# A graph layer's main loop: 13 steps of twelve sub-blocks in place of 26 of six

**Profile.** One profiled execution on the slowest core, in us unless ns is written; L12 is line 12 of the kernel. 1 busy time (PEld: TensorE's weight loads), 2 busy tenths in 40 slices (PEclk: granted clock), 3 DMA queues, 4 the chain that ended last, 5 costly groups with the idle time before them and its releaser, 6 DMA issues.

```text
span 688.7 us, 22709 instructions
## 1 busy us (share of the span) xinstructions
PE 613.1 (89%) x7936; PEld 558.7 (81%) x7936; DVE 386.3 (56%) x1473; ACT 307.2 (45%) x444; POOL 463.6 (67%) x473
## 2 busy tenths in 40 slices
PE   0774899899999999989999899899899899898996
PEld 0333698788988988979889889899799799797996
DVE  7866535635555556556555664654555555745532
ACT  2993324435345444354454444444443444434430
POOL 7302777777777777777777777777777777777400
PEclk9996579999999999999999999899899999999899
DMA  9246467757565556565655655565465566655501
GB/s 242 53 159 219 133 203 219 204 166 209 177 170 175 164 178 173 158 188 164 186 161 172 187 177 155 158 178 167 134 191 172 139 190 174 175 155 167 146 2 35
DMA packets 83775, 113.28 MB, mean 164 GB/s; under 512 B 23607, under 2 KB 56223, under 8 KB 83659
## 3 DMA queue, kind: packets, MB, share of 16 engines
q1 hardware_dynamic: 61285, 65.85, 31.9%
q0 software_dynamic: 21904, 44.88, 23.8%
q10 hardware_dynamic: 470, 1.06, 0.6%
HBM read 103.75 MB, written 8.00 MB: 162 GB/s over the span
## 4 chain that ended last, share of the span: by engine, by line
PE 67%; ACT 10%; DVE 7%; issue 5%; POOL 4%; DVEq 4%; DMA 2%; ACTq 1%; SPq 0%; POOLq 0%
PE apply_ps L1034 22%; PE win_ps L1001 21%; PE count_ps L1019 11%; PE win_ps L1007 5%; ACT counts L569 4%; POOL gathered L477 4%; ACT counts L554 3%; ACT h L519 2%; PE turn_ps L945 2%; DVE counts L807 2%; DVEq L779 1%; DMA h<-x 1%; PE turn_ps L946 1%; PE turn_ps L947 1%; DVEq L807 1%
## 5 line engine op out<-in xcount | busy, mean ns | idle before, releaser
L477 POOL DMA_INDIRECT gathered<-h_table,gather_idx x455 | 443.6, 975 | 173.4 <-issue 163.8
L569 ACT CAST counts<-count_ps 128x600 f32 (+1 forms) x325 | 231.1, 711 | 351.1 <-PE count_ps L1019 338.4
L1034 PE MATMUL apply_ps<-counts,parts 128*128 128x137 bf16 (+1 forms) x3822 | 295.2, 217 | 9.2 <-ACT counts L569 3.4
L1034 PEld LDWEIGHTS apply_ps<-counts,parts 128*128 128x128 bf16 x3822 | 249.3, 102 | 35.5 <-issue 9.4
L1001 PE MATMUL win_ps<-hot,edge_rows 128*128 128x64 f32 x1560 | 261.4, 284 | 0.9 <-DVE acc L792 0.9
L1001 PEld LDWEIGHTS win_ps<-hot,edge_rows 128*128 128x128 f32 x1560 | 225.2, 201 | 4.4 <-issue 1.0
L807 DVE TENSOR_TENSOR counts<-counts,count_ps 128x50 f32 x299 | 112.5, 376 | 202.5 <-ACT counts L569 187.0
L1019 PE MATMUL count_ps<-hot_code,hot_lo 128*128 128x325 bf16 x650 | 150.7, 315 | 31.1 <-DVE counts L807 22.7
L774 DVE TENSOR_SCALAR hot_code<-iota_h,code_t 128x650 bf16<-128x650 f16 x325 | 130.8, 402 | 0.2
L1019 PEld LDWEIGHTS count_ps<-hot_code,hot_lo 128*128 128x128 bf16 x650 | 58.7, 115 | 38.0 <-issue 36.4
L773 DVE TENSOR_SCALAR hot_lo<-iota_h,lo_t 128x128 bf16<-128x128 f16 x325 | 85.4, 263 | 2.9 <-PE count_ps L1019 2.8
(11 more groups left out here) (114 smaller groups left out, 212.6 us busy)
## 6 DMA issues: line engine op xcount, KB each, us to landing
edge_rows<-edge_attr SPq DMA_DIRECT2D x156, 320.0 KB
gathered<-h_table,gather_idx POOLq DMA_INDIRECT x455
h_table<-parts SPq DMA_DIRECT2D x5, 768.0 KB
h<-x SPq DMA_DIRECT2D x4, 768.0 KB, 5.9
out<-h SPq DMA_DIRECT2D x12, 256.0 KB
h<-x SPq DMA_DIRECT2D x5, 512.0 KB, 9.8
h_table<-parts SPq DMA_DIRECT2D x1, 576.0 KB
edge_rows<-dst ACTq DMA_DIRECT2D x1, 390.0 KB
```

The lines of the kernel that those rows point to most:

```text
L477: pool.indirect_dma_start(gathered[:, slot, j, :], None, h_dram, bass.IndirectOffsetOnAxis(ap=gather_idx[:, g, j:j + 1], axis=0)).then_inc ...
L569: act.copy(o.rearrange("p (a q) w -> p a q w", a=2), count_ps[:, 2 * (k % 2):2 * (k % 2) + 2, 0:HALF].rearrange("p a (q w) -> p a q w", w= ...
L1034: last = pe.matmul(apply_ps[:, 0:n], parts[:, m // PARTS, m % PARTS, :], counts[:, i % 2, m // PARTS, 0:n], start=m == 0, stop=m == NT * P ...
```

**Timings so far.**

| | before |
|---|---|
| time, median of 3 runs (range) | 687.06 us (686.84 to 690.08) |
| the profiled execution: time, span | 690.5 us, 688.7 us |
| TensorE matmul busy | 613.1 us (89%) |
| GpSimd busy | 463.6 us (67%) |
| VectorE busy | 386.3 us (56%) |
| ScalarE busy | 307.2 us (45%) |
| indirect gathers, apply products | 455, 3822 |

**Task.**

```python
h = jnp.maximum(_layernorm(x, axis=-1), 0.0)                  # x: (6250, 128)
agg_src  = segment_sum(h[src], dst, num_segments=6250)        # 100000 edges, sorted by dst
agg_edge = segment_sum(edge_attr_128, dst, num_segments=6250)
out = x + relu(concatenate([h, agg_src, agg_edge], axis=1) @ W.T + b)
```

**Change tried.** A step has twelve sub-blocks, five of them counted (25 tiles), so there are still 65 counted and 91 gathered ones, but 13 windows of 221 columns and 1911 apply products. In the last step 94 of the last window's own 147 products are already dealt out over its slots. TensorE gets 16 products of 384 columns ahead of the loop and two more in each slot of the first step (120); nobody reads them. x and out pass through four slots of 4 tiles (`xo`); h lies in the memory of the count tables until these are used. One more group of nodes is finished behind the loop.

```diff
-SPS = 6
+SPS = 12
-COUNTED = tuple(3 - i % 2 for i in range(STEPS))
-ORDER = {3: (0, 3, 1, 4, 2, 5), 2: (2, 0, 3, 1, 4, 5)}
-FIRST_ORDER = (0, 1, 2, 3, 4, 5)
+COUNTED = (5,) * STEPS
+ORDER = (5, 0, 6, 1, 7, 8, 2, 9, 3, 10, 4, 11)
+FIRST_ORDER = (0, 1, 5, 2, 6, 3, 7, 4, 8, 9, 10, 11)
+LAST_ORDER = (0, 5, 1, 6, 2, 7, 3, 8, 4, 9, 10, 11)
...
-NC = {15: 137, 10: 95}
+NC = {25: 221}
...
-APPLY_FROM, APPLY_TO = 2, (SPS - 1) * J
-COUNTS_TO = SPS * J - 2
-FIRST_COUNTS_TO = COUNTED[0] * J
+APPLY_FROM = 2
+APPLY_TO = [(SPS - 1) * J] * (STEPS - 1) + [40]
+ADD_AT = [SPS - 1] * (STEPS - 1) + [9]
+COUNTS_TO = [25] + [SPS * J - 2] * (STEPS - 2) + [42]
+FINAL_FROM = 51
+BUSY_AHEAD, BUSY_SLOT = 16, 2
+FINAL = [min(max(NT * PARTS * (k - FINAL_FROM) // 14, 0), NT * PARTS) for k in range(SPS * J + 1)]
...
+XR = 4
...
-        h = sb("h", [P, NT, F], FP32)
+        xo = sb("xo", [P, XR, FB, F], FP32)
...
+        h = lent[:, HI * CB - NT * F:HI * CB].rearrange("p (t f) -> p t f", f=F)
...
+                def stay_busy(count):
+
+                    for _ in range(count):
+                        pe.matmul(apply_ps[:, 0:PARTS * F], minus_eye[:, :], parts[:, 0, :, :].rearrange("p a f -> p (a f)"),
+                                  start=True, stop=True)
...
                 pe.wait_ge(parts_ready, NCH)
                 pe.wait_ge(h_ready, NCH)
+                stay_busy(BUSY_AHEAD)
...
+                            if i == 0:
+                                stay_busy(BUSY_SLOT)
                             if i > 0:
                                 if at == APPLY_FROM:
                                     open_apply(i - 1)
-                                apply(i - 1, APPLY[at], APPLY[at + 1])
+                                apply(i - 1, APPLY[i][at], APPLY[i][at + 1])
+                                if i == STEPS - 1:
+                                    if at == FINAL_FROM:
+                                        open_apply(i)
+                                    apply(i, FINAL[at], FINAL[at + 1])
...
-                open_apply(STEPS - 1)
+                pe.wait_ge(apply_added, STEPS - 1)
+                turn(LATE - 1)
+                done, half = FINAL[SPS * J], (FINAL[SPS * J] + NT * PARTS) // 2
+                apply(STEPS - 1, done, half)
+                for t in range(FB):
+                    finish_tile(LATE - 1, t)
                 for g in range(LATE, len(GROUPS)):
                     turn(g)
-                apply(STEPS - 1, 0, NT * PARTS)
+                apply(STEPS - 1, half, NT * PARTS)
```

More of the change, by code:

```diff
@@ L72 @@
 PARTS = 3
-NC = {15: 137, 10: 95}
-SLACK = 12
+NC = {25: 221}
+SLACK = 16
 CLEAR = {n: v - 2 * SLACK for n, v in NC.items()}
-CB = 127 + CW
+CB = 222
 assert CB >= max(NC.values())
@@ L80 @@
 assert all((CLEARED_AT + 1) * (CW - 1) < v for v in CLEAR.values())
-NPACK = 8
-SUB_MID, SUB_SLACK = 200, 55
+NPACK = 15
+SUB_MID, SUB_SLACK = 440, 80
 ESLOTS = 5
@@ L90 @@
 EARLY_NODES = 80
-TURNED_AT = 2
-APPLY_FROM, APPLY_TO = 2, (SPS - 1) * J
-COUNTS_TO = SPS * J - 2
-FIRST_COUNTS_TO = COUNTED[0] * J
+TURNED_AT = 3
+APPLY_FROM = 2
[3 more added lines that the diff above has]
+FINAL_FROM = 51
 LOAD_AT = 2
-APPLY = [min(max(NT * PARTS * (k - APPLY_FROM) // (APPLY_TO - APPLY_FROM), 0), NT * PARTS) for k in range(SPS * J + 1)]
-COUNTS = [[min(n * k // (COUNTS_TO if i > 0 else FIRST_COUNTS_TO), n) for k in range(SPS * J + 1)] for i, n in enumerate(TILES)]
+BUSY_AHEAD, BUSY_SLOT = 16, 2
+APPLY = [[min(max(NT * PARTS * (k - APPLY_FROM) // (to - APPLY_FROM), 0), NT * PARTS) for k in range(SPS * J + 1)] for to in APPLY_TO]
+FINAL = [min(max(NT * PARTS * (k - FINAL_FROM) // 14, 0), NT * PARTS) for k in range(SPS * J + 1)]
+COUNTS = [[min(n * k // to, n) for k in range(SPS * J + 1)] for to, n in zip(COUNTS_TO, TILES)]
 GW = 448
@@ L111 @@
 LAST_STEP = [-(-(t1 * P + EARLY_NODES) // STEP_NODES) - 1 for t0, t1 in GROUPS]
-FINISHED_IN = [i + 2 for i in LAST_STEP if i + 2 < STEPS]
+FINISHED_IN = [i + 2 for i in LAST_STEP if i + 2 <= STEPS]
 LATE = len(FINISHED_IN)
-assert len(set(FINISHED_IN)) == LATE and LATE == len(GROUPS) - 2 and SPS * SUB * N % E == 0
-XCH = ((0, 12), (12, 24), (24, 36), (36, NT))
+assert len(set(FINISHED_IN)) == LATE and LATE == len(GROUPS) - 2 and SPS * SUB * N % E == 0 and FINISHED_IN[-1] == STEPS
+XR = 4
 def gnn_program(nc, x, src, dst, edge, W, b, out):
@@ L177, in gnn_program @@
         lent = counts_flat[:, :].bitcast(FP32)
+        h = lent[:, HI * CB - NT * F:HI * CB].rearrange("p (t f) -> p t f", f=F)
+        assert 3 * ROW + NT * F <= HI * CB
+        free_rows = gathered[:, :, :, :].rearrange("p k j f -> p (k j f)").bitcast(FP32)
         rel_sub = lent[0:ROWS, 0:ROW]
         iota_i = lent[:, ROW:ROW + 2 * HALF].bitcast(I32)
[L180 to L183, removed]
+        lo_f = free_rows[0:ROWS, 0:ROW]
+        falls = lent[0:ROWS, 2 * ROW:3 * ROW]
+        tile_base = free_rows[0:1, ROW:ROW + TPR * ROWS].bitcast(I32)
+        offs = free_rows[0:1, 2 * ROW:2 * ROW + TPR * ROWS].rearrange("a (i t) -> a i t", t=SPS * J)
         part_packed = falls[0:1, 0:STEPS * NPACK].rearrange("a (i k) -> a i k", k=NPACK)
@@ L216, in gnn_program @@
         turned, turn_copied = sem("turned"), sem("turn_copied")
-        group_done, group_read, out_ready, stored = (sem(n) for n in ("group_done", "group_read", "out_ready", "stored"))
+        group_done, group_read, out_ready = (sem(n) for n in ("group_done", "group_read", "out_ready"))
         h_stored = sem("h_stored")
@@ L241, in gnn_program @@
         g_dve = sem("g_dve")
-        x_back = [sem(f"x_back{c}") for c in range(len(XCH))]
+        x_back, out_stored = ([sem(f"{name}{k}") for k in range(XR)] for name in ("x_back", "out_stored"))
         def in_use(r):
@@ L284, in order @@
         def order(i):
-            return FIRST_ORDER if i == 0 else ORDER[COUNTED[i]]
+            return FIRST_ORDER if i == 0 else LAST_ORDER if i == STEPS - 1 else ORDER
         def sub_at(n):
@@ L300, in tile_off @@
         def tile_off(words, c):
-            return (words[(c - 1) // 3] >> (8 * ((c - 1) % 3))) & 127
+            return nc.s_assert_within((words[(c - 1) // 3] >> (8 * ((c - 1) % 3))) & 255, 0, CB - CW,
+                                      skip_runtime_bounds_check_because="the general path is taken where an offset is over its limit")
         def sub_base(words, s):
-            return words[0] if s == 0 else words[0] + ((words[1 + (s - 1) // 3] >> (8 * ((s - 1) % 3))) & 255)
+            return words[0] if s == 0 else words[0] + ((words[1 + (s - 1) // 2] >> (10 * ((s - 1) % 2))) & 1023)
         def tile_at(k):
@@ L359, in _, with load_x @@
             general = sp.value_load(flag[0:1, 0:1], min_val=0, max_val=1)
-            def load_x(c):
-                t0, t1 = XCH[c]
+            def load_x(g):
+                t0, t1 = GROUPS[g]
+                if g >= XR:
+                    sp.wait_ge(out_stored[g % XR], 16 * (g // XR))
                 if t1 < NT:
-                    sp.dma_start(h[:, t0:t1, :], x_tiles(x, t0, t1)).then_inc(x_back[c], 16)
+                    sp.dma_start(xo[:, g % XR, 0:t1 - t0, :], x_tiles(x, t0, t1)).then_inc(x_back[g % XR], 16)
                 else:
-                    sp.dma_start(h[:, t0:NT - 1, :], x_tiles(x, t0, NT - 1)).then_inc(x_back[c], 16)
-                    sp.dma_start(h[0:NLAST, NT - 1, :], x[(NT - 1) * P:N, :]).then_inc(x_back[c], 16)
+                    assert t1 - t0 == 1
+                    sp.dma_start(xo[0:NLAST, g % XR, 0, :], x[t0 * P:N, :]).then_inc(x_back[g % XR], 16)
             def store(g):
@@ L371, in store @@
                 if t1 < NT:
-                    sp.dma_start(x_tiles(out, t0, t1), h[:, t0:t1, :]).then_inc(stored, 16)
+                    sp.dma_start(x_tiles(out, t0, t1), xo[:, g % XR, 0:t1 - t0, :]).then_inc(out_stored[g % XR], 16)
                 else:
-                    assert t1 - t0 == 1
-                    sp.dma_start(out[t0 * P:N, :], h[0:NLAST, t0, :]).then_inc(stored, 16)
+                    sp.dma_start(out[t0 * P:N, :], xo[0:NLAST, g % XR, 0, :]).then_inc(out_stored[g % XR], 16)
             with sp.If(general):
@@ L389, in _ @@
                             load(step, v * GSTEPS + step, g_in[k])
-                for c in range(len(XCH)):
-                    load_x(c)
                 for g in range(len(GROUPS)):
+                    load_x(g)
                     store(g)
@@ L402, in _ @@
                         load_indices(n // SPS + 1)
[L403 to L408, removed]
+                    i = n // SPS
+                    if n % SPS == 3 and i == 1:
+                        for g in range(XR):
+                            load_x(g)
+                    if n % SPS == 6 and i - 1 in FINISHED_IN:
+                        store(FINISHED_IN.index(i - 1))
+                    if n % SPS == 10 and i - 1 in FINISHED_IN:
+                        load_x(FINISHED_IN.index(i - 1) + XR)
                 for g, f in enumerate(FINISHED_IN):
```

(47 more changed lines are left out.)

**Outcome.** New time over old: 1.029, so slower.

| | before | after |
|---|---|---|
| time, median | 687.13 us (4 runs) | 708.15 us (4 runs, 707.31 to 708.93) |
| ratio, 95% interval | | 1.029 (1.027 to 1.032) |
| span of the profiled execution | 688.7 us | 706.9 us |
| twelve sub-blocks done at | 115.0 us | 123.8 us |
| the next 132 sub-blocks (11 new steps) | 508.1 us | 508.1 us |

The change made the kernel 3% slower, where 669 us was forecast. A sub-block is done when VectorE has added its window sum to `acc`; half-clock time is the sum of the stretches in which the granted clock was 1.2 and not 2.4 GHz. The four stages add up to the span. The eleven steps in the middle, where most of the gain was to come, took exactly as long as before; both ends got longer, by 8.8, 5.4 and 4.0 us.

The account below looks back on a forecast made before the run. TensorE and GpSimd's gathers were taken as almost level bounds: TensorE's 670.0 us less some 15 and 6, or the gather floor, gives 649; about 20 behind it makes 669 us, range 661 to 682.

Parts of the forecast that it names:

- The apply products would cost by columns, 95 ns on 221: TensorE's apply products in the loop: time goes by columns, 0.41 ns each, so 221 columns cost about 95 ns.
- Half as many ends of steps and an even dealing would give back some 6 of the 17.4 us that counts waited for joins: TensorE's counts in the loop: fewer step ends and more even dealing of counts save say 6 of 17.4 us waiting.
- 15 us over 13 pairs of old steps: Apply products on TensorE: two old steps took 15.1 us, one new one 14.0; some 15 us saved over 13 pairs.
- The gathers as a floor that sets the end at 649 us: GpSimd's gathers: without waits they end at 638.6; 6.2 us of landing and some 4 of products give 649.
- 22 us of unread products, mostly in time that TensorE waits: First step on TensorE: 136 unread products of 384 columns, some 22 us, mostly while it would wait for counts and gathers.
- About 20 us behind the loop: Behind the last sub-block: 18.7 us before; 5.0 us of products replace 6.26, one more group costs some 3: about 20.

**Why the prediction was wrong.**

The change made the kernel slower, 708.15 us after 687.13, by a cost that the prediction did not have: twelve times, once in each step but the last, VectorE stood still for 2.4 to 4.0 us to read 15 offset words in one place, TensorE waited 2.3 to 4.0 us for it (its next count of edges starts only when VectorE has joined an earlier one), and in all but one of these steps it then ran at 1.2 in place of 2.4 GHz for 3.4 to 6.8 us. The time at 1.2 GHz between 120 and 680 us went from 27.3 to 64.9 us, which alone is 18.8 us of lost work. With the words read in three places the kernel took 689.22 us; with them read in one place but TensorE kept busy in the wait by products that nobody reads it took 689.76. Either takes off 18 to 19 of the 21 us. With TensorE kept busy in these waits and the unread products of the first step left out it took 685.41 us. Most of the 16 us that are then still missing to the forecast of 669 lie at the ends: against the kernel before, the first twelve sub-blocks (the first step), the last twelve and what follows them took 6.9, 5.2 and 4.0 us longer in that run, and the eleven steps in between 20.4 us less.

Point by point:

- *The apply products would cost by columns, 95 ns on 221.* Right: 26 in a row behind the loop took 2.49 us, 96 ns each.

- *Half as many ends of steps and an even dealing would give back some 6 of the 17.4 us that counts waited for joins.* This step failed. Between 150 and 650 us the wait rose from 17.4 to 37.6 us, in the whole run from 22.7 to 49.2. The prediction counted how often the boundary of a step is passed, and not what is done once per step: the change raised the offset words of a step (`NPACK`, the word slices of `packed`) from 8 to 15, and most reads of six and eight words took 1.41 and 1.86 us, where two had taken 0.53. Halving the steps did not halve the reads; two old steps read 8 and 6 words in two places, a new one 15 in one.

- *The clock.* The prediction had no term for it. In the kernel before, TensorE's waits were at most 1.2 us from 142 to 442 us, and the clock stood at 2.4 GHz all that time; behind five later waits of 1.7 us it fell four times. After, eleven of the twelve long waits were followed by a fall: after a wait of 3.58 us, TensorE did 48 products in 7 us where it did 80 in the next 7. The Trainium skill describes this in "TensorE: Matmul & The Clock Gate", section "HAM oscillation — how this bites in real kernels", for waits on DMAs: a wait that comes in every pass of a loop has the clock fall anew in every pass. The trace agrees, here with a wait on VectorE, in eleven of twelve steps. All in all the 64.9 us at 1.2 GHz are some 32 us of lost work in a span of 707.

- *15 us over 13 pairs of old steps.* In the eleven steps in the middle the saving per pair may have been about right (see below), but the first and the last step do not share in it. Before, the first window was applied within the first twelve sub-blocks; after, that step has no apply products and was no shorter (done at 123.8 us after 115.0). Its first count started at 67.4 us in place of 60.0, and from there on it took 56.4 us after 55.0. Without the unread products the count started at 61.6 us, and TensorE, with neither these nor an apply to do, ran at 0.50 of its clock, where it had run at 0.69 before: from its first count on the step then took 57.3 us. The last step holds a whole window and 94 products of the next. At some 95 ns each that is 8.9 us more there, and the last twelve sub-blocks took 54.6 us after 49.2. The chain of waits in the last sub-blocks and behind them shows these products on the path (start us, us):

```profile
673.73 0.96 PE apply_ps L1049 x10
...
675.10 1.05 PE apply_ps L1049 x11
...
688.26 2.49 PE apply_ps L1049 x26
...
694.28 2.59 PE apply_ps L1049 x27
```

  What is said here of the last step is read from the traces; no run moved these products.

- *The gathers as a floor that sets the end at 649 us.* A floor they are, but they did not set the end. Even with TensorE kept busy and without the first step's unread products, when the last gather was issued at 644.0 us, the last sub-block was done at 664.0: TensorE had the last step's products still to do.

- *22 us of unread products, mostly in time that TensorE waits.* Right in size, as taking them out made the kernel only 2.8 us faster with the long waits left as they were, and 4.3 us with TensorE kept busy in these. The reason is another: without them TensorE waited 9.5 us for joins in that step, not 22. What paid for the 120 products within the step was the clock, 0.89 in place of 0.50. The 16 ahead of the loop came behind the wait there, not in it, and put the first count off by 5.8 us.

- *About 20 us behind the loop.* Right: counted as the prediction did, from the end of the last gathered sub-block's products, 21.0 us after 18.7 (from VectorE's last add 20.4 after 16.4).

The middle could give what was hoped for: with TensorE busy in the long wait the eleven steps took 486.4 us in place of 508.1. Some 8.5 of these 21.7 us are the clock, though: the kernel before spent 20.5 us of these sub-blocks at 1.2 GHz, this run 3.4. The 13 us left are 1.2 us a step, where the apply products were to give 1.15; no run measured that by itself.

That the wait alone, without the clock's fall, costs little was not shown; the read in three places left as much idle time of TensorE in these steps (40.6 us after 41.2) in shorter pieces and was as fast as the kernel before, which points that way.

**What to carry to other kernels.**

Where steps are merged, list what each engine does once per step and ask whether it grows with the step: a read of control words that was harmless in small pieces can hold an engine for microseconds when it is put together. On TensorE the price of a wait is not its length alone: look at the granted clock of the stretch behind it, and break up a wait that returns in every pass, or give TensorE something to do in it. Work that is moved from one stage to another need not shorten the first: here the step that lost its apply products ran at a lower clock and was no faster, while the step that got more of them became longer.

**What the runs showed of the hardware.**

- A read of words into VectorE's registers took 0.31 us for one, 0.53 for two, 0.75 for three, 1.19 for five, 1.41 for six and 1.86 for eight, some 0.22 us for each more (medians or the commonest value in the two traces); a few reads of six and eight were shorter, 0.82 and 0.61. VectorE does nothing else meanwhile: where 15 words stood in one place it was idle for 2.4 to 4.0 us. These reads are from on-chip memory. The Trainium skill's "Runtime: NRT & Kernel Launch", section "Instruction fetch mechanics", gives about 0.2 us per register for reads from HBM. The 0.22 us per word measured here agree with it, but for the few short reads.
- Products that nobody reads can pay: 240 of them in twelve waits took the kernel from 708.15 to 689.76 us, while 136 at its start, which raised the first step's granted clock from 0.50 to 0.89, cost 2.8 us; the 16 of them that stood before the first count put it off by 5.8 us.
